# Order of the weight loads and of GpSimd's first work in a fused attention and expert layer

### What is the reference?

```python
# x (64,128,512), ctx_512 (64,128,128); 16 heads, K=128, D_CQ=384, R=64
h = layernorm(x)
q = (h @ Wq.T).reshape(B, S, 16, 128)
q_big = rope(einsum('bshk,hkq->bshq', q, w_kc_q))      # 384 wide
kv_r = rope(ctx)
q_r = einsum('bshq,hqr->bhsr', q_big, W_qr)
k_r = einsum('bld,hdr->bhlr', kv_r, W_kr)
attn = softmax(einsum('bhsr,bhlr->bhsl', q_r, k_r))
ctx_c = einsum('bhsl,bld->bhsd', attn, kv_r)
x = x + concat_heads(einsum('bhsd,hkd->bhsk', ctx_c, w_kc_kv)) @ Wo.T
x = x + experts(layernorm(x))   # 8 experts, top 2, gated by silu
```

### Which lines change?

On the sync engine, the two loads of the next pair's query weights are issued ahead of the store of the current pair's second key weights. On GpSimd, the first three weight splits wait until VectorE has normalised its two rows.

```diff
@@ sync engine, slot(t)
+                load_wq(t, 0)
+                load_wq(t, 1)
                 if t.splits(0):
                     store_kcq(t.p, 1)
-                load_wq(t, 0)
-                load_wq(t, 1)
                 if t.splits(-1):
                     store_wq(t.pair(-1), 0)
@@ GpSimd, ahead of the slots
             deviations(0)
+            pool.wait_ge(xn_ready, 2)
             for i in range(3):
                 split_lo(0, i)
             pool.wait_ge(consts_loaded, 48)
```

### What does the profiler show before the change?

One profiled execution on the slowest core, in us unless ns is written; L12 is line 12 of the kernel. 1 busy time (PEld: TensorE's weight loads), 2 busy tenths in 40 slices (PEclk: granted clock), 3 DMA queues, 4 the chain that ended last, 5 costly groups with the idle time before them and its releaser, 6 DMA issues.

```text
span 3335.9 us, 47132 instructions
## 1 busy us (share of the span) xinstructions
PE 3279.6 (98%) x17120; PEld 2376.5 (71%) x17152; DVE 2492.2 (75%) x4454; ACT 1266.1 (38%) x3588; POOL 1784.7 (54%) x1499
## 2 busy tenths in 40 slices
PE   6899999999999999999999999999999999989999
PEld 4667777777777777777777777777777777764444
DVE  5668878787887878787878788787878787764443
ACT  3333343434343433334343434343343434342322
POOL 5565646455554646464645556464646465435444
PEclk9899999999999999999999999999999999999999
DMA  6447554544545454545454454545454544547564
GB/s 223 156 159 232 164 184 141 184 156 157 177 150 179 140 194 139 194 136 182 152 176 157 158 179 136 197 137 188 144 182 146 187 149 133 165 151 275 221 227 164
DMA packets 179957, 572.94 MB, mean 172 GB/s; under 512 B 18704, under 2 KB 32912, under 8 KB 158992
## 3 DMA queue, kind: packets, MB, share of 16 engines
q1 hardware_dynamic: 177424, 566.79, 49.8%
q0 software_dynamic: 2304, 3.15, 0.7%
HBM read 507.68 MB, written 68.48 MB: 173 GB/s over the span
## 4 chain that ended last, share of the span: by engine, by line
PE 96%; DVE 1%; POOL 1%; DMA 1%; ACT 0%; issue 0%; SPq 0%; POOLq 0%
PE ps_q L1221 11%; PE ps_q L1137 8%; PE ps_q L1138 8%; PE ps_q L1139 8%; PE ps_out L1137 7%; PE ps_out L1139 7%; PE ps_out L1138 7%; PE ps_big L1137 5%; PE ps_big L1138 5%; PE ps_big L1139 5%; PE ps_big L1352 5%; PE ps_s L1238 4%; PE ps_s L1245 3%; PE ps_s L1137 2%; PE ps_s L1366 2%; PE ps_s L1139 2%
## 5 line engine op out<-in xcount | busy, mean ns | idle before, releaser
L579 POOL TENSOR_TENSOR rot<-rot,turned 128x512 f32<-128x512 f32 x768 | 980.8, 1292 | 1208.1 <-DVE turned L1047 1042.7
L1011 DVE TENSOR_TENSOR acc<-ps_out,acc 128x512 f32<-128x512 f32 x512 | 354.2, 692 | 175.7 <-PE ps_out L1139 162.0
L748 ACT ACTIVATE q_hi<-ps_q 128x512 fp32r<-128x512 f32 x256 | 153.2, 598 | 762.6 <-PE ps_q L1139 762.6
L753 ACT ACTIVATE probs<-ps_s,neg_max 128x128 f32<-128x128 f32 x1024 | 361.2, 370 | 176.7 <-DVE neg_max L1015 176.7
L1137 PE MATMUL ps_out<-v_ring,ctx_hi 128*128 128x512 f32 x1024 | 412.6, 403 | 7.6 <-DVE acc L1011 5.1
L1137 PE MATMUL ps_q<-xt_hi,wq_ring 128*128 128x512 f32 x1024 | 399.5, 390 | 5.0 <-DVE q_lo L990 3.5
L1139 PE MATMUL ps_out<-v_ring,ctx_lo 128*128 128x512 f32 x1024 | 400.3, 391 | 0.0
L1138 PE MATMUL ps_out<-v_ring,ctx_hi 128*128 128x512 f32 x1024 | 399.8, 390 | 0.0
L1138 PE MATMUL ps_q<-xt_lo,wq_ring 128*128 128x512 f32 x1024 | 398.9, 390 | 0.0
L1139 PE MATMUL ps_q<-xt_hi,wq_ring 128*128 128x512 f32 x1024 | 398.7, 389 | 0.0
L990 DVE TENSOR_TENSOR q_lo<-ps_q,q_hi 128x512 fp32r<-128x512 f32 x256 | 177.1, 692 | 268.7 <-ACT q_hi L748 268.7
(11 more groups left out here) (145 smaller groups left out, 6528.8 us busy)
## 6 DMA issues: line engine op xcount, KB each, us to landing
wq_ring<-wq_split SPq DMA_DIRECT2D x240, 512.0 KB, 3.3
v_ring<-v_split SPq DMA_DIRECT2D x120, 1024.0 KB, 4.9
kcq_ring<-kcq_split SPq DMA_DIRECT2D x240, 384.0 KB, 3.1
wide<-weight_rows SPq DMA_DIRECT2D x16, 2048.0 KB, 9.2
acc<-x_dram SPq DMA_DIRECT2D x32, 512.0 KB, 4.0
attended<-acc SPq DMA_DIRECT2D x32, 512.0 KB, 5.2
y<-attended SPq DMA_DIRECT2D x16, 1024.0 KB, 6.1
kept<-attended SPq DMA_DIRECT2D x16, 1024.0 KB, 11.4
```

The costliest lines, as they stand in the source:

```text
L579: nc.gpsimd.tensor_tensor(rot[:, at, j], rot[:, at, j], turned[:, j], ALU.add).then_inc(rot_sum, 1)
L753: last = nc.scalar.activation(probs[:, side, b], ps_s[side][:, b * P:(b + 1) * P], ACT.Exp, bias=neg_max[:, side, b:b + 1], accum_out=row_ ...
L1011: nc.vector.tensor_tensor(acc[:, b], ps_out[:], acc[:, b], ALU.add).then_inc(acc_added, 1)
```

### How long did it take before?

| | |
|---|---|
| time, median of 3 runs | 3337.76 us (3332.8 to 3342.29) |
| profiled execution: its own time | 3337.85 us |
| its span | 3335.9 us |
| mean granted TensorE clock | 0.994 of full speed |
| PE busy | 3279.6 us (98%) |
| VectorE (DVE) busy | 2492.2 us (75%) |
| GpSimd (POOL) busy | 1784.7 us (54%) |
| ScalarE (ACT) busy | 1266.1 us (38%) |
| chain that ended last | PE 96%, DVE 1%, POOL 1%, DMA 1% |

### What was predicted before the run?

The prediction took TensorE to bound the kernel once the first group is over. Its terms, 13 us of waits, 9 us of clock, 3 us from the first two pairs and 1 us at the start, gave 26 us: 3312 us, range 3299 to 3325.

### Did it help?

Run time went down by 0.94%.

The kernel after takes 3306.76 us (median of 4 runs, 3303.92 to 3308.3), against 3338.35 us for the kernel before in the same comparison (4 runs, 3332.8 to 3342.29): a ratio of 0.9906, 95% interval 0.9888 to 0.9923, so 31.6 us less. The prediction's 3312 us lay 5 us above it, and its range of 3299 to 3325 us held it.

A forecast was written before the change was run, and what follows sets the result against it.

The forecast's parts named there:

- A microsecond won in the first group reaches the end: After the first group TensorE bounds the kernel, never idle at 400 to 460 us, so time won earlier should reach the end unchanged.
- Waits of TensorE: Over 40 to 220 us, three quarters of TensorE's 17.2 us of waits for probabilities and value weights goes: 13 us.
- The clock: From 60 to 220 us the lower clock costs some 17 us; with fewer gaps half comes back, 9 us.
- The first two pairs: At the start of the first group, the pairs without exponentials give about 3 us.
- The wait for the norms: At the start, holding back GpSimd's split shortens VectorE's 1.22 us shift; everything behind it comes 1 us sooner.
- The strongest way to the other side: Earlier loads collide with other transfers, the store delays the key weights' reload, held-back splits delay the first query: about 3340 us.

### Why was the prediction right in its time, and which of its terms were off?

**The main cause.** In the first group the load of the next query weights stood behind a store that waits for GpSimd, and ScalarE, working in order, waited for that load ahead of exponentials that had nothing to do with it. With the load out of the store's way ScalarE's wait fell from 25.8 to 2.7 us over 40 to 220 us, TensorE's waits for probabilities and value weights from 17.2 to 3.8 us, and the kernel from 3338.35 to 3306.76 us. That this is the cause is shown twice: with the new order of transfers and nothing else the kernel took 3306.83 us, and with the old order but ScalarE's exponentials ahead of the late weights it took 3312.87 us, beside 3331.56 us for the kernel before. With only the first of the two loads put ahead of the store it took 3307.6 us. In slots 2 to 6, the ones of the first group that have exponentials, the lateness of the weights by itself cost little: with the exponentials first these slots took 123.2 us together, against 149.2 us in the kernel before and 122.1 us in the kernel after.

**A microsecond won in the first group reaches the end: right.** Slots 0 to 6 are 34.3 us shorter between the two profiled executions and the spans differ by 34.3 us; slot 7 takes 23.96 us in both, and from 400 to 460 us TensorE is busy all 60 us at full clock in both.

**Waits of TensorE, 13 us forecast: right mechanism, somewhat small.** The recorded waits fell by 13.4 us and all of TensorE's idle time by 17.6 us. The way was longer than the prediction had it: besides the probabilities, VectorE stood still in front of its reciprocal, and the rotation of the queries and the value weights behind that came late too. The chain of waits of the kernel before shows that; the list of waits only shows its two ends.

**The clock, 9 us forecast: the cause was right, this term was mis-sized for the two executions compared.** The prediction expected half of the clock loss back. TensorE's busy time fell by 16.7 us with the same matmuls, so nearly all of it came back. It is not a fixed amount: over 28 runs the mean clock of the kernel before was 0.994 in its slowest executions (about 3338 us) and 0.998 in its fastest (3325 us). With the order of transfers left as it was and TensorE's wait for the second head's probabilities filled with transposes that nothing needs, the clock rose to 0.998 to 0.999 and the time fell by 5.1 us, from 3332.15 to 3327.03 us, so the gap in TensorE's work is what brought most of the half clock. The remaining 20 us down to 3306.8 us are the wait itself, slot 1, and the little clock loss that was left; the runs do not split them further. The two levels and a fall when the engine idles are what the Trainium skill says in "TensorE: Matmul & The Clock Gate", section "What's actually happening"; the trace agrees, with a granted clock of 0.58 from 100 to 105 us in the kernel before, behind idle gaps of 1.83 and 0.79 us: the 12 matmuls that follow took 4.24 us, and the same 12 took 2.73 us in slot 5 of the kernel after, where the granted clock is 1.00.

**The first two pairs, 3 us forecast: about half of what was measured.** Changing the order only from slot 2 on took 3312.9 us, about 6 us more than changing it everywhere. Slot 1 gives most of it: 15.7 us with the new order in every profile, 18.9 to 20.4 us with the old. Slot 0 looks 3.1 us shorter in the two profiles compared, but with the old order it was as short in three of four other profiles: the kernel before happened to run a part of that slot (30 to 35 us, granted clock 0.76) at the lower clock. So these 3.1 us are not the work of the loads' order.

**The wait for the norms, 1 us forecast: the step that did not show.** Its local effect came: VectorE's shift took 0.16 instead of 1.22 us, the two norms 1.00 instead of 2.02 us, and the transposes began 1.6 us sooner. But in the two profiles compared the first query was rounded at 20.00 us instead of 20.10 us, since in the new one its first seven matmuls took 0.63 us or more each and in the old one nearly all took 0.39 or 0.40 us. Alone, the wait made no difference to the time (ratio 1.000, 0.9988 to 1.0012). Of the profiles without it, the four whose first query also began slowly rounded it at 21.6 to 22.6 us; up to 0.8 us of that is a later start of VectorE's shift (9.06 to 9.87 us). At the first rounding of slot 1 the two profiles with the wait stand at 34.7 and 34.8 us, the four at 36.3 to 37.3 us and the kernel before, which lost clock in slot 0, at 37.9 us. So the wait is worth an estimated 1 to 2 us by then (from these figures, less the later start), and about 1 us of the 3.2 us won by then is a chance of the execution compared; the times do not resolve that. The Trainium skill's "SBUF — State Buffer", section "Who interferes with whom", states that VectorE and GpSimd share a pair of ports under an exclusive lock. The trace agrees: the 4-element shift took as long as GpSimd's first split beside it (two splits took 2.49 us).

**The strongest way to the other side** was a collision of the earlier loads with other transfers that delays the key weights. It did not come. The five loads of key weights that ScalarE waited for at the end of each slot from 2 to 6, or just behind it, took 5.1 to 6.1 us from their issue to ScalarE's start in the kernel before, and 5.2 to 6.1 us in the kernel after, although in three of them the query load now goes out 1.3 us behind. The first of them, before (two rows) and after (three rows):

```profile
84.35 1.19 SPq L307 DMA_DIRECT2D kcq_ring_raw<-kcq_dram  x1
89.49 0.53 ACT L656 ACTIVATE kcq_ring<-kcq_ring_raw 128x384 fp32r<-128x384 f32 x1 [3.52 <-DMA kcq_ring_raw<-kcq_dram]
...
75.29 1.21 SPq L307 DMA_DIRECT2D kcq_ring_raw<-kcq_dram  x1
76.59 5.08 SPq L295 DMA_DIRECT2D wq_ring_raw<-wq_dram  x2
80.53 0.53 ACT L657 ACTIVATE kcq_ring<-kcq_ring_raw 128x384 fp32r<-128x384 f32 x1 [5.34 <-DMA kcq_ring_raw<-kcq_dram]
```

ScalarE's waits for key weights did grow over 40 to 220 us, from 26.2 to 38.4 us, but the new order of transfers is not needed for that: with the old order and the exponentials first they were 45.9 us, and with the old order and TensorE's gap filled 39.5 us. The loads are no slower, so the likely reason is that ScalarE comes to them sooner. They cost little: all of TensorE's idle time from 60 to 220 us is 4.4 us in the kernel after, against 17.9 us before.

### What carries over to other kernels?

When an in-order engine waits for a load, look at what stands behind that wait in its queue and at what stands ahead of the load in the issuing queue; here either of the two could be moved, and each gave most of the gain. Follow the chain of waits through the slow slot before pricing the terms, since a list of waits shows only its ends. Count a gap on TensorE at more than its length, but not at a fixed rate: executions of the kernel before differed by up to 14 us, in step with their mean clock. When a wait grows after a change, look at how long the transfer took from its issue before calling it a collision.

### What did the runs show of the hardware?

The kernel before spread over 14 us (3325.36 to 3339.21 us) in 13 runs, in step with its mean granted clock (0.998 to 0.994), while the four kernels without the gaps (both parts of the change, the order alone, the first load alone, the exponentials first) spread over 3.5 to 4.7 us, in 4 runs each. Filling the largest gap of slots 2 to 6 with transposes that nothing needs narrowed the spread to 3.5 us in 11 runs, against 9 us in the 15 runs of the kernel before beside them, with ScalarE's waiting for query weights left nearly as it was (24.3 us).

A gap does not bring the lower clock every time. In the kernel before idle gaps of 1.83 and 0.79 us stand ahead of the stretch at 0.58. In the profile with the wait for the norms alone there are gaps of 1.88 and 1.19 us, and the granted clock from 100 to 110 us stayed at 1.00; behind the gap of slot 5 in the same profile it was 0.54 from 155 to 160 us. TensorE's first rows behind the gaps, two of the kernel before and two of the other profile:

```profile
100.70 1.05 PE L1245 MATMUL ps_s<-ident,probs 128*128 128x128 f32 x4 [1.83 <-POOL probs L590]
102.55 2.07 PE L1155 MATMUL ps_rows<-wo_raw,kc_kv_raw 128*128 128x512 f32 x2 [0.79 <-DVE v_ring L985]
...
97.39 0.66 PE L1246 MATMUL ps_s<-ident,probs 128*128 128x128 f32 x4 [1.88 <-POOL probs L590]
99.23 1.13 PE L1156 MATMUL ps_rows<-wo_raw,kc_kv_raw 128*128 128x512 f32 x2 [1.19 <-DVE v_ring L986]
```

At the start of the kernel after, the first query's matmuls took 0.63 us each up to about 18.6 us although the granted clock of 0 to 18 us is given as 1.00; a duration beside the clock column tells more there than the column alone. In six of the eight profiles the first query began that slowly (first matmul 0.77 us), in two it did not (0.47 us); the kernels of those two, the one before and the one with the new order from slot 2 on, do nothing else at the start than the others without the wait for the norms. These same two are the ones whose slot 0 took 17.8 and 17.96 us, against 14.7 us in the six others, with a granted clock of 0.76 to 0.90 between 30 and 40 us. So an execution that had the high clock early lost it again in slot 0, and the first query of slot 1 was rounded later in these two (37.90 and 38.89 us) than in any of the six (34.7 to 37.3 us). What brought the high clock early in these two is not shown; it is a reason not to read a change of 3 us in the start from one pair of profiles.
